# 128-row routed blocks with tokens stationary, and attention rows loaded by GpSimd, in a transformer layer

**Profiler page.** One profiled execution on the slowest core, in us unless ns is written; L12 is line 12 of the kernel. 1 busy time (PEld: TensorE's weight loads), 2 busy tenths in 40 slices (PEclk: granted clock), 3 DMA queues, 4 the chain that ended last, 5 costly groups with the idle time before them and its releaser, 6 DMA issues.

```text
span 4705.4 us, 86361 instructions; the slowest of 8 cores (4645.1 to 4705.4 us)
## 1 busy us (share of the span) xinstructions
PE 4319.3 (92%) x35106; PEld 2731.9 (58%) x35106; DVE 837.3 (18%) x1793; ACT 2474.9 (53%) x2092; POOL 262.3 (6%) x321
## 2 busy tenths in 40 slices
PE   5999999999999999999999956558999999999989
PEld 2444446666666666666666623224466767676754
DVE  1435561000000000000000022222011111111126
ACT  2331108999999999999999921222011111111113
POOL 0000000000000000000000000000201111111111
PEclk9999999999999999999999977779999999999999
DMA  8983229755644453333333332223735432344168
GB/s 221 251 243 120 93 93 162 100 95 95 113 76 77 68 109 72 77 77 77 73 60 72 64 121 96 107 93 122 251 121 202 180 123 107 120 155 147 43 169 314
DMA packets 159054, 583.36 MB, mean 124 GB/s; under 512 B 60240, under 2 KB 89040, under 8 KB 131408
## 3 DMA queue, kind: packets, MB, share of 16 engines
q0 software_dynamic: 50624, 292.65, 28.4%
q1 hardware_dynamic: 96528, 209.68, 13.0%
q10 hardware_dynamic: 11520, 75.50, 5.1%
HBM read 759.96 MB, written 249.82 MB: 215 GB/s over the span
## 4 chain that ended last, share of the span: by engine, by line
PE 90%; DMA 3%; DVE 2%; ACT 2%; issue 2%; another core or an unknown queue 0%; SPq 0%; DVEq 0%; ACTq 0%; POOL 0%; POOLq 0%
PE pS L359 21%; PE pS L368 19%; PE pS L323 9%; PE pS L551 7%; PE pS L524 7%; PE pS L533 7%; PE pS L414 5%; PE pS L319 5%; PE pS L448 2%; PE pS L457 2%; PE pS L564 2%; DMA p_atn<-at_sp 2%; ACT p_expS L620 1%; PE pS L507 1%; DMA p_wv<-wv 1%
## 5 line engine op out<-in xcount | busy, mean ns | idle before, releaser
L620 ACT ACTIVATE p_expS<-pS,cexpb 128x1536 bf16<-128x1536 f32 x1366 | 1962.6, 1591 | 82.5 <-PE pS L359 78.0
L368 PEld LDWEIGHTS pS<-p_vtb,p_expS 128*128 128x128 bf16 x8192 | 521.5, 97 | 179.8 <-issue 22.9
L368 PEld LDWEIGHTS pS<-vtb,p_expS 128*128 128x128 bf16 x8192 | 521.4, 97 | 173.7 <-issue 15.6
L368 PE MATMUL pS<-p_vtb,p_expS 128*128 128x129 bf16 x8192 | 582.8, 220 | 11.1 <-issue 10.5
L368 PE MATMUL pS<-vtb,p_expS 128*128 128x129 bf16 x8192 | 582.5, 220 | 5.5 <-issue 4.9
L359 PE MATMUL pS<-qtb,ktb 128*128 128x512 bf16 x2048 | 552.5, 378 | 6.7 <-DVE p_dir L737 1.9
L359 PE MATMUL pS<-qtb,p_ktb 128*128 128x512 bf16 x2048 | 553.1, 378 | 5.5 <-ACT p_expS L620 1.5
L551 PE MATMUL pS<-wsl,acb 128*128 128x512 bf16 x1472 | 347.6, 400 | 51.3 <-DVE hbk L902 51.3
L751 DVE COPY p_avc<-pS 128x264 f32<-128x264 f32 x64 | 27.7, 433 | 1854.7 <-PE pS L368 1854.7
L524 PE MATMUL pS<-hbk,wsl 128*128 128x256 bf16 x2944 | 353.1, 273 | 4.3 <-DVE hbk L902 4.3
L693 ACT ACTIVATE sg_b<-pS 128x256 bf16<-128x256 f32 x184 | 70.7, 384 | 542.2 <-PE pS L524 525.1
(11 more groups left out here) (126 smaller groups left out, 2743.3 us busy)
## 6 DMA issues: line engine op xcount, KB each, us to landing
wsp<-wall POOLq DMA_DIRECT2D x48, 2048.0 KB, 16.1
p_xs<-xT ACTq DMA_DIRECT2D x64, 1024.0 KB, 10.8
hs_sp<-p_zt POOLq DMA_DIRECT2D x46, 512.0 KB, 5.1
eo_sp<-eo SPq DMA_DIRECT2D x46, 512.0 KB, 3.1
p_swr<-hs_sp SPq DMA_DIRECT2D x44, 512.0 KB
p_xb<-xmine SPq DMA_DIRECT2D x16, 1024.0 KB, 6.6
x_sp<-p_xb SPq DMA_DIRECT2D x16, 1024.0 KB, 3.8
x1b<-x_sp SPq DMA_DIRECT2D x16, 1024.0 KB
```

The source lines that it names most:

```text
L368: return pe.matmul(av_acc(s), expS[c // 3 % 3][:, c % 3 * 512 + s * 128: c % 3 * 512 + (s + 1) * 128], vtb[u // 16 % 2][:, k * VW: k * VW ...
L620: ac.activation(expS[G % 3][:, 0:w], pS[:, G % 2 * 1536: G % 2 * 1536 + w], AF.Exp, bias=cexpb[:], scale=float(HD ** -0.5)).then_inc(ac_ex ...
```

**Old kernel.**

| what | value |
|---|---|
| median of 3 runs | 4700.75 us (4695.33 to 4713.12) |
| profiled execution | 4706.96 us, span of its slowest core 4705.4 us |
| TensorE matmul busy | 4319.3 us, 92% of the span |
| ScalarE / VectorE / GpSimd busy | 53% / 18% / 6% |
| granted TensorE clock, 3000 to 3100 us (output projection) | 0.78 |
| granted TensorE clock, 3500 to 4500 us (routed blocks) | 0.97 to 0.98 |
| first gate matmul, last routed down matmul | 3453.5 us, 4536.7 us |
| moved in the four 10 us slices from 3520 us on | 324, 315, 279, 391 GB/s |

**Reference program.**

```python
x = _layernorm(x + attn(x))            # attn: q, k, v, rope, softmax, ..., out @ Wo
h = _rmsnorm(x, rms_weight)
topv, topi = top_k(softmax(h @ router_w), 2)
g = einsum('td,edf->tef', h, w_gate)   # only the two chosen experts matter
u = einsum('td,edf->tef', h, w_up)
eo = einsum('tef,efd->ted', silu(g) * u, w_down)
moe = einsum('te,ted->td', w_dense, eo)
sh = silu(h @ sw_gate) * (h @ sw_up) @ sw_down
x = _layernorm(x + moe + sh)
```

**Modification.** B becomes 128, so NB goes from 23 to 39 blocks and the padded rows from 5888 to 4992. In gate and up the tokens become stationary (`hbk`) and the weights move, 512 columns at a time; the outputs have tokens on partitions, so the products `an` are transposed on TensorE (`act_transpose`) and copied by ScalarE to `acb` before the down projection. A block's down projection runs in two passes over the four banks, of four feature tiles each, around the second transpose. Removed lines are left out where the code above shows them. The next block's rows are transposed through the banks of the first gate and up half. Rows of hs_sp are prefetched four blocks ahead. Separately, the loads of `atn` move from SyncE, where each stood behind the stores of a tile, to GpSimd, where each waits only for its buffer.

```diff
-B = 256
-BT = B // 128
+B = 128
...
+            def rows_transpose(b):
+                pe.wait_ge(d_hn[b % 4], 16 * (b // 4 + 1))
+                for hf in range(2):
+                    if b and hf == 0:
+                        pe.wait_ge(ve_ba, 2 * (b - 1) + 1)
+                    elif b:
+                        pe.wait_ge(ac_ba, 2 * (b - 1) + 1)
+                    for j in range(8):
+                        tp = pe.transpose((bank_u(0) if hf == 0 else bank_g(0))[:, j * 64:(j + 1) * 64].bitcast(BF16),
+                                          block_rows(b)[:, (hf * 8 + j) * 128:(hf * 8 + j + 1) * 128], sid_b[:])
+                    tp.then_inc(pe_bt, 1)
+
+            def gate_up(b, k, out):
+                pe.wait_ge(d_w[k], 16 * (b + 1))
+                for j in range(NJ):
+                    mm = pe.matmul(out, hbk[b % 2][:, j * 128:(j + 1) * 128], wsl[k][:, j * 512:(j + 1) * 512],
+                                   start=(j == 0), stop=(j == NJ - 1))
+                mm.then_inc(pe_bg if k % 2 == 0 else pe_bu, 1)
+
+            def act_transpose(b, hf):
+                pe.wait_ge(ve_ba, 2 * b + hf + 1)
+                for i in range(4):
+                    tp = pe.transpose(bank_g(hf)[:, i * 64:(i + 1) * 64].bitcast(BF16),
+                                      an[hf][:, i * 128:(i + 1) * 128], sid_b[:])
+                tp.then_inc(pe_ba, 1)
+
+            def down(b, q, hf):
+                if hf == 0 and q % 2 == 0:
+                    pe.wait_ge(d_w[4 + q // 2], 16 * (b + 1))
+                if hf == 0 and b:
+                    pe.wait_ge(ac_bd, 4 * (b - 1) + q + 1)
+                for i in range(4 * hf, 4 * hf + 4):
+                    mm = pe.matmul(DB[q][:], acb[b % 2][:, i * 128:(i + 1) * 128],
+                                   wsl[4 + q // 2][:, i * 1024 + (q % 2) * 512: i * 1024 + (q % 2) * 512 + 512],
+                                   start=(i == 0), stop=(i == NFC - 1))
+                if hf == 1:
+                    mm.then_inc(pe_bd, 1)
+
+            rows_transpose(0)
...
+                pe.wait_ge(ve_bt, 2 * b + 2)
+                gate_up(b, 0, bank_g(0))
+                gate_up(b, 1, bank_u(0))
+                if b:
+                    pe.wait_ge(ac_ba, 2 * b)
+                gate_up(b, 2, bank_g(1))
+                act_transpose(b, 0)
+                gate_up(b, 3, bank_u(1))
                 if b + 1 < NB:
...
+                    rows_transpose(b + 1)
+                pe.wait_ge(ac_ba, 2 * b + 1)
+                down(b, 0, 0)
+                down(b, 1, 0)
+                act_transpose(b, 1)
+                down(b, 2, 0)
+                down(b, 3, 0)
+                pe.wait_ge(ac_ba, 2 * b + 2)
                 for q in range(4):
...
+                    down(b, q, 1)
...
+                for hf in range(2):
+                    ac.wait_ge(pe_bg, 2 * b + hf + 1)
+                    if b:
+                        ac.wait_ge(ve_ba, 2 * (b - 1) + hf + 1)
+                    ac.activation(sg_b[hf][:], bank_g(hf), AF.Silu).then_inc(ac_bs, 1)
+                for hf in range(2):
+                    ac.wait_ge(pe_ba, 2 * b + hf + 1)
+                    if b >= 2 and hf == 0:
+                        ac.wait_ge(pe_bd, 4 * (b - 1))
+                    ac.copy(acb[b % 2][:, hf * 512:(hf + 1) * 512], bank_g(hf)[:, 0:256].bitcast(BF16)).then_inc(ac_ba, 1)
+                if b >= 4:
+                    ac.wait_ge(d_eo[b % 4], 16 * (b // 4))
                 for q in range(4):
...
+                    ac.wait_ge(pe_bd, 4 * b + q + 1)
+                    ac.copy(eo[b % 4][:, q * 512:(q + 1) * 512], DB[q][:]).then_inc(ac_bd, 1)
...
-            def load_atn(n):
...
-                sp.dma_start(out=atn[n % 2][:], in_=at_sp[n * 128:(n + 1) * 128, :]).then_inc(d_atn[n % 2], 16)
...
-                if n + 2 < NMY:
-                    load_atn(n + 2)
...
+                if b >= 6:
+                    sp.wait_ge(pe_bt, 2 * (b - 4) + 2)
+                sp.dma_start(out=block_rows(b)[:], in_=hs_sp[b * 128:(b + 1) * 128, :]).then_inc(d_hn[b % 4], 16)
...
+            for n in range(NMY):
+                if n >= 2:
+                    po.wait_ge(pe_at, 2 * (n - 2) + 2)
+                po.dma_start(out=atn[n % 2][:], in_=at_sp[n * 128:(n + 1) * 128, :]).then_inc(d_atn[n % 2], 16)
...
+                    if k < 4:
+                        po.wait_ge(pe_bg if k % 2 == 0 else pe_bu, 2 * (b - 1) + k // 2 + 1)
                     else:
-                        po.wait_ge(pe_bd, 4 * BT * (b - 1) + 2 * BT * (k - 3))
+                        po.wait_ge(pe_bd, 4 * (b - 1) + 2 * (k - 3))
```

More of the change, by code:

```diff
@@ L180, in build_nc @@
     sl_f = [al(f"sl_f{i}", (128, NMY), F32) for i in range(2)]
-    nb8 = al("nb8", (128, 64), F32)
+    nb8 = al("nb8", (128, 8 * MB), F32)
     nbk = al("nbk", (128, 8), F32)
@@ L184, in build_nc @@
     cbe = al("cbe", (128, 8), F32)
-    bcm = al("bcm", (128, NB * 8), F32)
     ebk = al("ebk", (128, NB), F32)
     same = al("same", (128, NB), F32)
-    wif = al("wif", (128, NB * 6), F32)
     al = mkalloc("p4", start=TOP64)
@@ L194, in build_nc @@
     sg_s = [al(f"sg_s{i}", (128, 512), BF16) for i in range(3)]
+    bcm = al("bcm", (128, NB * 8), F32)
+    wif = al("wif", (128, NB * 6), F32)
     WO3 = P3_OFF
@@ L205, in build_nc @@
           for i in range(4)]
-    sg_b = [nc.alloc_sbuf_tensor_at(f"sg_b{i}", [128, B], BF16, offset=TOP64 + 60 * 1024 + i * 512)
+    sg_b = [nc.alloc_sbuf_tensor_at(f"sg_b{i}", [128, 512], BF16, offset=TOP64 + 60 * 1024 + i * 1024)
             for i in range(2)]
+    an = [nc.alloc_sbuf_tensor_at(f"an{i}", [128, 512], BF16, offset=TOP64 + 62 * 1024 + i * 1024)
+          for i in range(2)]
     x1b = [nc.alloc_sbuf_tensor_at(f"x1b{i}", [128, 2048], F32,
@@ L241, in by_te, with block_rows, bank_g, bank_u @@
         return ap.rearrange("p (e t) -> p t e", t=NMY)
-    def block_rows(b, tt):
-        return hsc[2 + tt] if b == 0 else hn[(b % 2) * BT + tt]
+    def block_rows(b):
+        return hsc[2 + b] if b < 2 else hn[b % 4]
+    def bank_g(hf):
+        return pA[:, hf * 1024: hf * 1024 + 512]
+    def bank_u(hf):
+        return pA[:, hf * 1024 + 512: hf * 1024 + 1024]
     def tail_bank(n, q):
@@ L288, in build_nc @@
         d_w = [sem(f"d_w{i}") for i in range(6)]
-        d_hn = [sem(f"d_hn{i}") for i in range(2 * BT)]
+        d_hn = [sem(f"d_hn{i}") for i in range(4)]
         pe_bt = sem("pe_bt"); ve_bt = sem("ve_bt")
         pe_bg = sem("pe_bg"); pe_bu = sem("pe_bu"); ac_bs = sem("ac_bs"); ve_ba = sem("ve_ba")
+        pe_ba = sem("pe_ba"); ac_ba = sem("ac_ba")
         pe_bd = sem("pe_bd"); ac_bd = sem("ac_bd")
-        d_eo = [sem(f"d_eo{i}") for i in range(2 * BT)]
+        d_eo = [sem(f"d_eo{i}") for i in range(4)]
         d_sd = sem("d_sd")
@@ L494, in tensor_program @@
             pe.wait_ge(ve_rt, 21)
[L496 to L509, removed]
@@ L511, in tensor_program @@
-            block_transpose(0)
-            for b in range(NB):
[L513 to L536, removed]
-                if b + 1 < NB:
-                    block_transpose(b + 1)
-                for q in range(4):
[L540 to L555, removed]
@@ L557, in tensor_program @@
-            pe.wait_ge(ac_bd, 4 * BT * NB)
+            def rows_transpose(b):
[9 more added lines that the diff above has]
+                    tp.then_inc(pe_bt, 1)
@@ L558, in tensor_program @@
+            pe.wait_ge(ac_bd, 4 * NB)
             pe.wait_ge(d_sd, 32)
@@ L687, in scalar_program @@
             for b in range(NB):
[L688 to L694, removed]
-                for q in range(4):
[L696 to L702, removed]
+                for hf in range(2):
[10 more added lines that the diff above has]
+                    ac.wait_ge(d_eo[b % 4], 16 * (b // 4))
+                for q in range(4):
+                    ac.wait_ge(pe_bd, 4 * b + q + 1)
+                    ac.copy(eo[b % 4][:, q * 512:(q + 1) * 512], DB[q][:]).then_inc(ac_bd, 1)
             for n in range(NMY):
@@ L896, in evict_rows @@
             def evict_rows(b):
[L897 to L905, removed]
+                for hf in range(2):
+                    ve.wait_ge(pe_bt, 2 * b + hf + 1)
+                    if b >= 2 and hf == 0:
+                        ve.wait_ge(pe_bu, 2 * (b - 1))
+                    ve.tensor_copy(hbk[b % 2][:, hf * 1024:(hf + 1) * 1024],
+                                   (bank_u(0) if hf == 0 else bank_g(0)).bitcast(BF16)).then_inc(ve_bt, 1)
             evict_rows(0)
             for b in range(NB):
[L909 to L917, removed]
+                for hf in range(2):
+                    ve.wait_ge(ac_bs, 2 * b + hf + 1)
+                    ve.wait_ge(pe_bu, 2 * b + hf + 1)
+                    if b:
+                        ve.wait_ge(pe_ba, 2 * (b - 1) + hf + 1)
+                    ve.tensor_tensor(an[hf][:], sg_b[hf][:], bank_u(hf), ALU.mult).then_inc(ve_ba, 1)
                 if b + 1 < NB:
@@ L1028, in sync_program @@
```

(45 more changed lines are left out.)

**Effect.** Change in run time: -7.5%.

The changed kernel takes 4345.7 to 4358.1 us, against 4695.3 to 4713.1 us before: a ratio of 0.9254, with a 95% interval of 0.9218 to 0.929. Executions in which one die ran at a lower clock are left out of all comparisons here. The profiled execution took 4345.7 us; its slowest core spans 4344.1 us, where the slowest core of before spanned 4705.4 us.

A forecast was written before the change was run, and what follows sets the result against it. TensorE was taken to set the pace in both changed stages. From 4701 us, 225 for the output projection and 135 for the routed blocks were subtracted, giving 4341; predicted 4340 us, range 4270 to 4425.

The forecast's parts named there:

- the first gain: Output projection: attention-row waits and slow matmul halves go, saving 14 x 16.2 = 225 us.
- the second, 135 us: Routed blocks: 1084 us for 23 blocks of 256 rows becomes 950 us for 39 of 128, waits included.
- The slow half that followed each wait: Output projection: the first half's 32 matmuls, 9.49 us after each wait, should fall to the second half's 7.07.
- one sampled tile of 32.7 us: Output projection before: a tile's period, read from 2954.75 to 2987.48, taken as 32.7 us.
- forecast at 16.5 us: Output projection after: a tile is two halves of 7.07 us plus about 2.4 us of transposes and router.
- hidden behind the next tile: Output projection: LayerNorm takes about 10 us and was claimed to hide behind the next tile.
- forecast 885 us for 39 blocks without waits: Routed blocks: 39 x 21.2 = 827 us of matmuls plus some 57 us for 24 transposes per block.
- 120 ns for a matmul of 256 columns: Routed gate and up before: 120 ns per 256 columns; afterwards 221 ns per 512 columns.
- Weights, forecast 55 us: Routed blocks: single-buffered expert weights land late, about 8 us at each of seven expert changes.
- the forecast's way to a slower kernel: Routed weights: parts land one after another, waits grow about 85 us seven times, about 4870 us; slower given 0.02.
- the forecast's 10 us of small waits: Routed blocks: 10 us added for small waits, on top of 885 us and the 55 us for weights.
- Its 1084 us: Routed blocks before: 23 blocks of 256 rows take 1084 us, the base for the gain of 135.

**Why the prediction was right.**

The time was forecast at 4340 us and measured at 4345.7 to 4358.1 us. The main cause has two parts. In the output projection TensorE no longer waits some 14 us per tile for attention rows, because their loads no longer stand behind a tile's stores; the stage falls by 207 us. The routed experts compute 4992 padded rows in place of 5888, which is seven blocks of 22.06 us or 154 us less, of which the loads of expert weights take 56 us back. That the sum came out nearly exact is in part luck: the first gain was forecast 18 us too high, and the second, 135 us, 15 us lower than the 150 of the slowest core.

- **Attention rows, forecast 225 us, measured 207.** The cause was right: with the loads changed alone the kernel took 4471.6 to 4491.6 us, and the output projection fell from 494 to 287 us on the median core. It was the place in SyncE's order that cost the time, not the queue: with SyncE issuing the loads ahead of the tile's stores the stage took 288.8 us. The slow half that followed each wait went too, as forecast: the granted clock of the stage rose from 0.77 to 1.00. The term was mis-sized at both ends. Before, one sampled tile of 32.7 us stood for all; from the third tile's transposes (2762.9 us) to the last tile's (3179.2 us) a tile took 32.0 us on average. After, a tile was forecast at 16.5 us and takes 17.3, of which 1.1 us is a wait: the copy of the transposed rows stands behind the normalisation in ScalarE's order, which the forecast had hidden behind the next tile. The 14 tiles at 32.0 - 17.3 us give 206 us. (The forecast's own 14 x 16.2 is 227, not 225.)
- **Matmuls of the routed blocks, forecast 885 us for 39 blocks without waits, measured 860.** The forecast set 120 ns for a matmul of 256 columns before against 221 ns for one of 512 columns after, as if the new form were 8% cheaper per column. This step failed. By start times they are 109 and 216 ns, the same pace per column within 1%; the 120 ns came from busy times that overlap at the end of every group of 16, and the 221 ns from the duration of a group of 32, whose last matmul also ends after the next one's start. Only the 221 ns entered the sum; it makes up 18 of the 25 us by which the forecast was too long, for 39 blocks of 22.06 us are 860. The Trainium skill, page "TensorE: Matmul & The Clock Gate", section "Back-to-back issue gap", gives N / 2.4 + 2.5 ns at the full clock as the gap of a single isolated matmul, which is 109 and 216 ns, and about 131 ns at 512 columns for a stream of weight loads and matmuls. The trace, a stream in which every matmul has its own weight load, shows the first figures and not the second.
- **Rows or form.** At 22.06 us a block, 46 blocks, the 5888 rows of before, would be 1015 us against 1042.5: the form by itself would bring 28 us, which no run measures alone. The eviction wait ahead of the down projection is gone (37 us in all on a core at full clock), the transposes of the products cost 20 us (0.44 us per block), and the rest comes from the pace of matmuls and row transposes. With the weights' loads on top nothing is left of it: with 46 blocks of 128 rows the stage took 1080.5 us, 38 us more than the old form. The gain of this stage is rows alone, 148.5 us from 46 blocks to 39.
- **Weights, forecast 55 us, measured 56.** Seven expert changes were priced at about 8 us each, without a working. One change in the trace costs 30.9 - 22.1 = 8.9 us, and with all later weight loads left out the stage fell from 932.0 to 876.0 us. The mechanism is the one forecast, a part freed in one block and needed in the next before it has landed: the second down part of that change is needed 17.2 us after its load is issued and arrives after 23.3. Parts did not land one after another, which was the forecast's way to a slower kernel; in the 40 us around a change the DMA engines moved 311 to 395 GB/s. (By its own terms, seven times 85 us on top of 4341, that way gives 4936 us and not 4870.)
- **The end of the stage, missed.** The shared expert's down weights are loaded into the first two parts once the last block has used them. That block is now half as long, so the tail waits 6.1 to 13.8 us for them, depending on the core; before, TensorE had no such wait. The forecast's 10 us of small waits covered it by luck.
- **The stage before, taken from the slowest core.** Its 1084 us held some 42 us that six other cores did not have (1041 to 1043 us): its waits for the eviction ahead of the down projections were 14 us longer in all than on core 5, and its down matmuls 26 us, at a granted clock of 0.97 against 1.00. This differs between executions of the same kernel: in one that took 4670.8 us every core spans 4644 to 4669. The median core gains 110 us in the routed blocks, less than the 135 forecast; the slowest core gains 150, more than that. For a median core the account nearly closes: 154 (rows) + 28 (form) - 56 (weights) - about 10 (shared down weights) = 116 us, and 110.5 were measured.

**What to carry to other kernels.**

A load that needs only a free buffer should not stand in a queue's order behind a store that needs the end of the tile: look at what each issue waits for, not at which engine issues it. When a block size is changed, count the padded rows first; here seven fewer blocks gave 148.5 us where that part gained 110.5 in all, so the new form with its weight loads gave part of it back. Smaller blocks shorten the time in which a single-buffered weight is replaced; price that at each change of weights as the time the last part takes to land, with all parts under way, against the time from its release to its next use (here 23.3 against 17.2 us), and add the slow clock after the wait.

**What the hardware showed that was not expected.**

The same short wait left the clock up on one core and went with a lower clock on another. Before, every routed block but the last waited for the same eviction ahead of its down projection. On core 5 the waits sum to 36.8 us (longest 1.7 us), the granted clock is 1.00 from 3460 to 4460 us, and the down matmuls average 379 ns; on core 1 they sum to 51.3 us (longest 2.9 us), the clock is 0.97, and the down matmuls average 400 ns. Core 1 itself shows both kinds of block:

```profile
3677.47 15.53 PE L551 MATMUL pS<-wsl,acb 128*128 128x512 bf16 x64 [2.37 <-DVE hbk L902]
...
3772.14 13.97 PE L551 MATMUL pS<-wsl,acb 128*128 128x512 bf16 x64 [1.78 <-DVE hbk L902]
```

Of its blocks, those whose 64 down matmuls took 15.4 us or more had all waited between 2.1 and 2.9 us; those at 13.97 us had waited 1.8 to 2.0 us, but for two that had waited 2.4 and 2.5. So the longer waits go with the slower blocks, but not always, and a cause is not shown: what made the waits longer on core 1 was not tried.

After, waits for weights are longer and the clock is below 1.00 on every core (0.97 to 0.98 over 3250 to 4150 us). Slices of 10 us around one expert change show it (core 5; window, length and busy us of each engine, granted clock, DMA share, GB/s):

```profile
3650.00:3660.00 10.00, 10.00 (x48) 4.51 (x46) 0.69 (x1) 1.69 (x3) 3.67 (x4) 1.00 0.98 356
3660.00:3670.00 10.00, 7.73 (x53) 4.08 (x51) 1.89 (x3) 1.66 (x3) 1.98 (x2) 1.00 1.00 324
3670.00:3680.00 10.00, 5.13 (x18) 2.04 (x19) 0.00 (x0) 0.60 (x2) 0.00 (x0) 0.66 0.30 85
3680.00:3690.00 10.00, 10.00 (x48) 4.54 (x47) 0.69 (x1) 2.34 (x4) 3.69 (x4) 1.00 0.34 107
```

The DMA engines are full until 3670; TensorE waits 6.04 us for the second down part, and the 24 matmuls after it take 6.75 us, where 24 take 5.34 us at the full 2.4 GHz. The share of 0.66 in that slice is a mix of the two levels, 1.2 and 2.4 GHz. The wait of 1.09 us a little earlier left the clock at 1.00.
